# Gated memory on blocks of 64 tokens with its gates in rows, and attention without its last routing copy

## The diff under test

In the memory, a tile of 128 tokens is worked on as two squares of 64 x 64 (one for each sequence) where it was one square of 128 x 128, and the mask's matmul per step is gone. The exponents, the products and the weighing each have twice as many matmuls, of 64 columns and (the last) 64 rows. The gates are computed with the gates on the partitions and 512 tokens in the row: the gate weights, zero-padded to 32 columns, are what TensorE holds, and the tokens stream, once for four groups; the running sum is a scan on VectorE. The mean of a head is taken from the values by GpSimd in the first part, so the centring of the result is gone from VectorE. In the attention, the last predicated copy and its bit are gone; VectorE multiplies the step between neighbours by the positive and by the negative part of the place, and TensorE adds both products.

```diff
-            def gate_products(g):
-                pe.wait_ge(s["q_kept"], g + 1)
-                pe.wait_ge(s["c_kept"], g + 1)
-                if g % 4 == 0 and g:
-                    pe.wait_ge(s["gates_done"], g // 4)
-                for t in range(T):
-                    o = pg[:, (g % 4 * T + t) * 2 * NH:(g % 4 * T + t + 1) * 2 * NH]
-                    pe.matmul(o, qt[:, toks(g, t)], gate_w[:, 0, :], start=True, stop=False)
-                    last = pe.matmul(o, ct[:, toks(g, t)], gate_w[:, 1, :], start=False, stop=True)
+            def gate_products(q):
+                pe.wait_ge(s["q_kept"], 4 * q + 4)
+                pe.wait_ge(s["c_kept"], 4 * q + 4)
+                if q:
+                    pe.wait_ge(s["floor_done"], q)
+
+                pe.matmul(p_in[:, :], later_row[:, :], later[:, :], start=True, stop=False, skip_group_check=True)
+                for k, rows_of in ((0, qt), (1, ct)):
+                    for gate, o in ((0, p_in), (1, p_forget)):
+                        for j in range(4):
+                            last = pe.matmul(o[j * DH:(j + 1) * DH, :], gate_w[:, k, gate, :],
+                                             rows_of[:, (q * 4 + j) * GT:(q * 4 + j + 1) * GT],
+                                             start=(k == 0 and gate == 1), stop=(k == 1), skip_group_check=True)
                 last.then_inc(s["gates_in"], 1)
 
-            def running_sums(q):
-                pe.wait_ge(s["logf_done"], q + 1)
-                if q:
-                    pe.wait_ge(s["msum_done"], q)
-                pe.matmul(pu[:, 0:QC], seq_tri[:, :], logf[:, :], start=True, stop=True)\
-                  .then_inc(s["cs_ready"], 1)
-
-            def turn_u(q):
-                pe.wait_ge(s["u_ready"], q + 1)
-                for k in range(4):
-                    last = pe.transpose(pu[:, k * P:(k + 1) * P], wide_u[:, k, :], const["ident"])
-                last.then_inc(s["ut_ready"], 1)
-
-            def turn_maxima(q):
-                pe.wait_ge(s["m_ready"], q + 1)
-                for k in range(4):
-                    last = pe.matmul(pu[:, k * TH:(k + 1) * TH], mt[:, k * P:(k + 1) * P], back_pick[:, :],
-                                     start=True, stop=True)
-                last.then_inc(s["mt_ready"], 1)
+            def turn_back(q):
+                pe.wait_ge(s["msum_done"], q + 1)
+                for k, rows_of in ((0, u), (1, msum)):
+                    for t in range(T):
+                        o = p_in[:, k * 4 * TH:(k + 1) * 4 * TH].rearrange("p (g t h) -> p t g h", g=4, t=T)[:, t]
+                        last = pe.matmul(o, rows_of[:, t * P:(t + 1) * P], back_pick[:, :], start=True, stop=True)
+                last.then_inc(s["turned_back"], 1)
...
-                pe.matmul(bank_a[:, n % 2], ident_b[:, :], mask[:, :], start=True, stop=False)
+                k = g % 4 * NH + h
                 for t in range(T):
-                    k = t * NH + h
-                    last = pe.matmul(bank_a[:, n % 2, t * P:(t + 1) * P], minus_pick[:, k * P:(k + 1) * P],
-                                     mt_b[:, g * P:(g + 1) * P], start=False, stop=(t == T - 1))
+                    for q in range(2):
+                        at = g // 4 * GT + t * P + q * S
+                        last = pe.matmul(bank_a[q * S:(q + 1) * S, n % 2, t * S:(t + 1) * S],
+                                         minus_pick[:, k * S:(k + 1) * S], mt_b[:, at:at + S], start=True, stop=True)
                 last.then_inc(s["d_ready"], 1)
...
                     for k in (h, h + 1):
                         rows = slice(k * DH, (k + 1) * DH)
-                        last = pe.matmul(product_bank(k)[:, t * P:(t + 1) * P], ct[rows, toks(g, t)], qt[rows, toks(g, t)],
-                                         start=True, stop=True)
+                        for q in range(2):
+                            tok = slice((g * T + t) * P + q * S, (g * T + t) * P + (q + 1) * S)
+                            last = pe.matmul(product_bank(k)[q * S:(q + 1) * S, t * S:(t + 1) * S], ct[rows, tok],
+                                             qt[rows, tok], start=True, stop=True)
                         if t == T - 1:
...
                     at = ((t % 2) * NH + h) * (DH + 1)
-                    last = pe.matmul(sums_bank(t // 2)[:, at:at + DH + 1], cm[:, n % 3, t * P:(t + 1) * P],
-                                     cv[:, g, t, h, :], start=True, stop=True)
+                    for q in range(2):
+                        seq = slice(q * S, (q + 1) * S)
+                        last = pe.matmul(sums_bank(t // 2)[seq, at:at + DH + 1], cm[seq, n % 3, t * S:(t + 1) * S],
+                                         cv[seq, g, t, h, :], start=True, stop=True)
                 last.then_inc(s["pv_done"], 1)
...
-                    cols = slice(t * P, (t + 1) * P)
+                    cols = slice(t * S, (t + 1) * S)
                     last = act.activation(dm[:, n % 2, cols], bank_a[:, n % 2, cols], ACT.Exp,
-                                          bias=u[:, g * T + t, h:h + 1])
+                                          bias=u_tok[:, g, t, h:h + 1])
                 last.then_inc(s["exp_done"], 1)
...
-                pool.tensor_copy(cv[:, g].rearrange("p t h d -> p (t h) d")[:, :, 0:DH],
-                                 c_in[:, g % NC].rearrange("p t (h d) -> p (t h) d", h=NH)).then_inc(s["c_copied"], 1)
+                heads = c_in[:, g % NC].rearrange("p t (h d) -> p (t h) d", h=NH)
+                half = DH // 2
+                pool.tensor_tensor(c_sum[:, g % 2, :, 0:half], heads[:, :, 0:half], heads[:, :, half:DH], ALU.add)
+                pool.drain()
+                while half > 1:
+                    half //= 2
+                    pool.tensor_tensor(c_sum[:, g % 2, :, 0:half], c_sum[:, g % 2, :, 0:half], c_sum[:, g % 2, :, half:2 * half], ALU.add)
+                    pool.drain()
+                pool.tensor_scalar(c_sum[:, g % 2, :, 0], c_sum[:, g % 2, :, 0], 1.0 / DH, None, ALU.mult)
+                pool.drain()
+                pool.tensor_tensor(cv[:, g].rearrange("p t h d -> p (t h) d")[:, :, 0:DH], heads,
+                                   c_sum[:, g % 2, :, 0:1].broadcast_to((P, TH, DH)),
+                                   ALU.subtract).then_inc(s["c_copied"], 1)
...
             def add_bias(q):
-                dve.wait_ge(s["gates_in"], 4 * q + 4)
-                wide = gate_b[:, :].rearrange("p (o k) -> p o k", o=1).broadcast_to((P, 4, T * 2 * NH))
-                dve.tensor_tensor(gates[:, q * 4 * T:(q + 1) * 4 * T, :].rearrange("p (g t) h -> p g (t h)", g=4),
-                                  pg[:, 0:2 * QC].rearrange("p (g k) -> p g k", g=4), wide, ALU.add)
-                dve.drain().then_inc(s["gates_done"], 1)
-
-            def log_forget(q):
+                dve.wait_ge(s["gates_in"], q + 1)
+                dve.tensor_scalar(forget[:, :], p_forget[:, :], gate_b[:, 1:2], None, ALU.add)
+                dve.drain().then_inc(s["forget_done"], 1)
+
+            def maxima(q):
                 dve.wait_ge(s["log_done"], q + 1)
-                dve.scalar_tensor_tensor(logf[:, :].rearrange("p (k h) -> p k h", h=NH),
-                                         gates[:, q * 4 * T:(q + 1) * 4 * T, NH:], 0.0, soft[:, :, :],
-                                         ALU.min, ALU.subtract)
-                dve.drain().then_inc(s["logf_done"], 1)
-
-            def input_minus_sum(q):
-                tiles = slice(q * 4 * T, (q + 1) * 4 * T)
-                run = pu[:, 0:QC]
-                dve.wait_ge(s["cs_ready"], q + 1)
-                dve.tensor_copy(cs[:, q], run)
-                dve.tensor_tensor(u[:, tiles, :], gates[:, tiles, 0:NH], run.rearrange("p (k h) -> p k h", h=NH),
-                                  ALU.subtract)
-                dve.drain()
-
-                for h in range(NH):
-                    dve.tensor_copy(wide_u[:, :, h * DH:h * DH + 3 * T].rearrange("p g (c t) -> p g c t", c=3),
-                                    u[:, tiles, h].rearrange("p (g o t) -> p g o t", t=T, o=1).broadcast_to((P, 4, 3, T)))
-                dve.drain().then_inc(s["u_ready"], 1)
-
-            def maxima(q):
-                dve.wait_ge(s["ut_ready"], q + 1)
-                if q:
-                    dve.wait_ge(s["mt_ready"], q)
-                dve.tensor_tensor_scan(mt[:, :], reset[:, :], pu[:, :], 0.0, ALU.add, ALU.max)
-                dve.drain().then_inc(s["m_ready"], 1)
+
+                dve.scalar_tensor_tensor(soft[:, :], forget[:, :], 0.0, soft[:, :], ALU.min, ALU.subtract)
+                dve.drain()
+                dve.tensor_tensor_scan(cs[:, :], keep[:, :], soft[:, :], 0.0, ALU.mult, ALU.add)
+                dve.drain()
+                dve.scalar_tensor_tensor(u[:, :], p_in[:, :], gate_b[:, 0:1], cs[:, :], ALU.add, ALU.subtract)
+                dve.drain()
+                dve.tensor_tensor_scan(mt[:, :], reset[:, :], u[:, :], 0.0, ALU.add, ALU.max)
```

(134 more changed lines are left out.)

59 lines of the change are left out of this document (27 added, 32 removed).

## The program it belongs to

```python
def _mlstm_forward(q, k, v, ...):                # q = layernorm of x, k = v = ctx (128 sequences of 64 tokens), 4 heads of 32
    igate = gate_input @ ig_kernel + ig_bias      # gate_input = [q, k, v]
    fgate = gate_input @ fg_kernel + fg_bias
    log_fg = jax.nn.log_sigmoid(fg)
    cums = ... cumsum(log_fg) over the 64 tokens
    log_D = where(causal, cums_i - cums_j, -inf) + ig_j
    D = jnp.exp(log_D - max_log_D)
    C = (qh @ kh.T) / sqrt(DH) * D
    normalizer = maximum(abs(C.sum(-1)), exp(-max_log_D))
    h = (C / (normalizer + EPS)) @ vh
    hn = (h - h.mean(-1)) * rsqrt(h.var(-1) + NORM_EPS) * outnorm_weight   # per head

def _cope(query, attn_logits, pos_emb):           # position-dependent part of the attention logits, 16 heads
    gates = jax.nn.sigmoid(attn_logits)
    pos = minimum(reverse_cumsum(gates), NPOS_MAX - 1)
    logits_int = jnp.einsum('hbsd,dn->hbsn', query, pos_emb[0])
    logits_ceil = take_along_axis(logits_int, ceil(pos))
    logits_floor = take_along_axis(logits_int, floor(pos))
    w = pos - floor(pos)
    return logits_ceil * w + logits_floor * (1.0 - w)
```

## Where the time went without the edit

| What | Value |
|---|---|
| time, median of 3 runs | 4705.87 us (4702.13 to 4707.45) |
| profiled execution, own time | 4721.25 us |
| its span in the profile | 4719.4 us |
| busy share of the span | PE 81%, DVE 74%, ACT 56%, POOL 28% |
| attention, 1900 to 3900 us: busy of 2000 us | PE 1735.2, DVE 1861.4, ACT 1461.3, POOL 295.1; granted clock 0.83 |
| second part of m0, 1050 to 1120 us: busy of 70 us | PE 70.0, DVE 37.6, ACT 25.4, POOL 20.4; granted clock 0.50 |
| first part of m1, 3960 to 4020 us: busy of 60 us | PE 57.1, DVE 31.0, ACT 17.4, POOL 16.0; granted clock 0.50 |
| second part of m1, 4080 to 4140 us: busy of 60 us | PE 60.0, DVE 31.2, ACT 21.3, POOL 17.6; granted clock 0.50 |

### One profiled run, no edit

One profiled execution on the slowest core, in us unless ns is written; L12 is line 12 of the kernel. 1 busy time (PEld: TensorE's weight loads), 2 busy tenths in 40 slices (PEclk: granted clock), 3 DMA queues, 4 the chain that ended last, 5 costly groups with the idle time before them and its releaser, 6 DMA issues. The chain is left out here.

```text
span 4719.4 us, 67451 instructions
## 1 busy us (share of the span) xinstructions
PE 3831.9 (81%) x20112; PEld 2475.4 (52%) x20113; DVE 3472.7 (74%) x5378; ACT 2664.0 (56%) x4967; POOL 1322.7 (28%) x996
## 2 busy tenths in 40 slices
PE   2599889799795986888888888888888876995269
PEld 1133333588565983454444444454544546884268
DVE  5799999645443435999999999999999994455733
ACT  2566667233233765776777777777777762331035
POOL 1177776313273003111101111111110102132543
PEclk9799999755577996887888878888888886555579
DMA  1000000411121220000000000000000003011222
GB/s 44 0 0 0 0 0 0 140 32 40 40 71 57 67 79 15 5 10 10 7 9 10 10 10 6 10 10 10 10 7 9 8 3 122 21 37 36 79 87 68
DMA packets 172416, 139.08 MB, mean 29 GB/s; under 512 B 21482, under 2 KB 155515, under 8 KB 171652
## 3 DMA queue, kind: packets, MB, share of 16 engines
q1 hardware_dynamic: 158308, 105.60, 7.5%
q0 software_dynamic: 13824, 29.98, 2.0%
HBM read 84.82 MB, written 51.20 MB: 29 GB/s over the span
## 5 line engine op out<-in xcount | busy, mean ns | idle before, releaser
L2214 DVE COPY_PREDICATED at_tab<-at_bit,at_tab 128x1040 f32<-128x1040 int16 (+5 forms) x384 | 837.5, 2181 | 38.6 <-issue 2.3
L478 POOL TENSOR_TENSOR sc_drive<-sc_num,sc_wx 128x1024 f32<-128x1024 f32 x128 | 452.9, 3538 | 185.9 <-DVE sc_wx L497 109.1
L1924 PE MATMUL at_at<-at_step,all_ident 128*128 128x512 f32 x512 | 264.4, 664 | 84.4 <-DVEq L2234 84.4
L1886 PE MATMUL at_pa<-at_qz,at_kf 32*128 32x512 f32 x512 | 319.2, 1008 | 11.7 <-ACT at_th L2036 5.6
L809 ACT ACTIVATE m_dm<-m_pa,m_u 128x128 f32<-128x128 f32 x512 | 146.3, 368 | 292.9 <-PE m_pa L714 292.9
L1895 PE MATMUL at_pa<-at_tri,at_th 128*128 128x128 f32 x2048 | 266.4, 288 | 51.5 <-ACTq L2045 33.6
L1895 PEld LDWEIGHTS at_pa<-at_tri,at_th 128*128 128x128 f32 x2048 | 253.5, 200 | 101.1 <-issue 61.8
L502 DVE TENSOR_TENSOR_SCAN sc_h<-sc_decay,sc_drive 128x1024 f32<-128x1024 f32 x128 | 291.9, 2280 | 6.6 <-POOL sc_drive L478 6.6
L2098 ACT ACTIVATE at_pr<-at_at,at_mx 128x128 f32<-128x128 f32 x1024 | 271.8, 416 | 30.8 <-DVEq L2204 23.9
L1826 POOL TENSOR_TENSOR at_xb<-at_x_in,at_bo 128x512 f32<-128x512 f32 x16 | 50.1, 3132 | 780.9 <-DVEq L2198 780.9
L1569 ACT ACTIVATE f_hid<-f_pf,f_ws 128x128 f32<-128x128 f32 x840 | 240.7, 369 | 45.8 <-PE f_pf L1522 45.5
(11 more groups left out here) (335 smaller groups left out, 8899.3 us busy)
## 6 DMA issues: line engine op xcount, KB each, us to landing
x<-m_x_in SPq DMA_DIRECT2D x48, 256.0 KB, 2.4
m_x_in<-x SPq DMA_DIRECT2D x48, 256.0 KB, 3.1
f_xr<-xs SPq DMA_DIRECT2D x76, 129.0 KB, 2.0
f_xr<-xs SPq DMA_DIRECT2D x140, 64.0 KB, 1.7
ys<-f_yo SPq DMA_DIRECT2D x136, 64.0 KB, 1.6
m_c_in<-in_ctx SPq DMA_DIRECT2D x32, 256.0 KB
r_x_in<-x SPq DMA_DIRECT2D x32, 256.0 KB, 2.6
W_wt<-in_l0f_cat SPq DMA_DIRECT2D x1, 4624.0 KB, 17.2
```

The costliest lines, as they stand in the source:

```text
L478: pool.tensor_tensor(drive[:, s], num[:, s], wx[:, s], ALU.mult).then_inc(drive_done, 1)
L1886: pe.matmul(pa[:, n % 2].rearrange("p (h q) -> p h q", h=HG), kf[own, c[2], tok_of(c)], qz[own, c[2], :, tok_of(c)], start=True, stop=True ...
L1924: last = pe.matmul(at[:, n * HG:(n + 1) * HG, :], const["ident"], step[:, n * HG:(n + 1) * HG, :], start=False, stop=True, skip_group_chec ...
L2214: dve.copy_predicated(tab[:, c, :, 0:n], bit[:, k % 2, :, 0:n], tab[:, c, :, 1 << k:W])
```

## A guess before measuring

The prediction took TensorE to bound the memory phases (GpSimd's sums then the first parts) and VectorE to be 93% busy in attention; gains of 85, 35 and 30 us sum to 150, giving 4560 us, range 4450 to 4700.

## Measured

Run time went down by 3.9%.

The kernel after takes 4518.47 us (median of 4 runs, 4517.64 to 4519.95), the kernel before 4704.0 us (4 runs): a ratio of 0.9605, 95% interval 0.9589 to 0.9622, 185 us less. The profiled execution of before took 4721.25 us, 17 us over its median, and that of after 4517.64 us, so the two traces differ by 203.6 us, of which some 17 us are not the change's.

A forecast was written before the change was run, and what follows sets the result against it.

The forecast's parts named there:

- a step falls by about 0.65 us: Second part of each memory phase: a step of about 3.6 us falls by 0.65, 85 us over 128 steps.
- nearly as they are: Second part of each memory phase: exponents and the products of q and k (1.0 us a step) hardly change.
- 35 us by gates in rows: First parts of both memory phases: gate matmuls streamed as rows take half or less, giving 35 us for both.
- the premise that TensorE is the bound: First part of m1: TensorE is bound, mostly by gate matmuls, 36.8 us of 110 for each of two inputs.
- GpSimd's sums would then hold the pace: First parts of the memory phases: once the gates are quicker, GpSimd's new sums set the pace; 35 us taken for both.
- 30 us: 64 us of VectorE, less for a fuller TensorE: Attention: VectorE saves 1.0 us a chunk, TensorE gets 4.1 more; 30 us if its clock rises from 0.83.
- The way to the slower side: Attention's clock stays 0.83 (+130 us), small matmuls cost as much per record, memory gains nothing: 4840 us; slower has chance 0.14.
- the sum of 150 us: Whole kernel: the foreseen gain from the memory's second parts, its first parts and attention together, 150 us.

## Afterwards

### Why the prediction was right on the side, and 42 us too high

**Main cause.** The second part of the two memory phases was bound by TensorE, at half clock and without a gap, and the blocks of 64 tokens took its work of a step from 3.61 to 1.89 us. The step went from 3.58 to 2.33 us, the two parts from 458.0 to 297.5 us: 160.5 of the 203.6 us between the traces. That TensorE was the bound is shown by the kernel before without the mask's matmul: the 0.41 us of that matmul came off every step, 52 us in all, with TensorE still full. That VectorE's lighter work was not it is shown by the kernel after with the centring put back on VectorE: 11 us more work in 70 us, as much a step as before the change, and the same 149 us a part. That a part of the weighing's gain comes from two small matmuls running beside each other is shown by doing the four of the first sequence first and then the four of the second: a step's weighing took 1.45 us in place of 1.00, and each part 15 us more. Whether it is their different rows or their different output partitions that lets them do so was not separated.

**The step that failed** is the size of the gain of a step. The prediction said that the mask's matmul (up to 0.6 us) goes and that weighing falls from 2.0 to 1.3, and then that "a step falls by about 0.65 us", 85 us in all. Its own two terms add up to 1.3; the half was taken away without a row for it. Measured from start to start: mask 0.41, weighing 0.70 (from 1.70, not 2.0, to 1.00), and exponents and products, which were left "nearly as they are", 0.14 and 0.47. That is 1.72 us; 0.4 to 0.5 of it became a wait of 1.55 us in every fourth step for the division that frees the bank of the sums, and the step fell by 1.25 us. No reason was given for leaving the products as they were. Their records fell from 0.13 us to 0.033 (32 in 1.06 us), a quarter, at twice the number. Half of that would follow from half the columns, and the other half goes with the two column halves that now alternate; both are argued, not tried.

**The first parts** were to give 35 us by gates in rows; they gave nothing (m0 9.5 us longer, m1 6.7 shorter, 2.8 longer together; against another trace with before's code in them, 14 longer). The gates did get quicker: 32 records of 512 columns for four groups take 4.9 us in m1 (3849.0 to 3853.9; the first records take 1.06 us each and the last 0.59, as the granted clock rose from 0.50 to 1.00), where 64 records of before took 13.6 (0.213 us each), and TensorE's busy time fell from 57.1 to 31.0 of 60 us. The step that failed here is the premise that TensorE is the bound: it was nearly full in that stretch, but over all of m1's first part it was busy for only 92.8 of 119 us and waited 25.8 us for the context's loads, before the change. That GpSimd's sums would then hold the pace was foreseen, and in part it is so: with a plain copy in their place the parts are 12 to 16 us shorter. But even with that copy they would have given only 13 us against before (225.4 for 238.7 us), and only 2 against another trace with before's code in them (227.5). The rest of the gain is lost elsewhere, since even then no engine is full, with transfers at 207 GB/s; what holds it was only argued.

**Attention** was to give 30 us: 64 us of VectorE, less for a fuller TensorE. It gave 34 in the traces and 40 by putting the old attention back, each uncertain by some 10, since the stage differs by up to 10 us between traces with the same attention. VectorE's busy time fell by 56.6 us (0.88 a chunk, foreseen 1.0), and its idle time rose from 146.1 to 168.8. Leaving out TensorE's added matmuls gave back 14 us by the two traces (12 to 21 against other traces of the same attention), so that is where most of the missing part went. The added records take 4.1 us a chunk, as foreseen, but TensorE's busy time rose by only 137.5 / 64 = 2.1 us: the granted clock rose from 0.82 to 0.87 in the stage, and the other records got cheaper. The way to the slower side needed the clock to stay, and it did not; it also needed small matmuls to cost as much per record as large ones, and a record of the weighing fell from 0.21 to 0.06 us.

So the sum of 150 us was made of 85, 35 and 30, and the traces have 160, -3 and 34 (the other 12 of their 203.6 us stand in stretches that the change does not touch). That the total came within 42 us is in part luck: the second parts were priced 75 us too low and the first parts at least 38 too high, and the two errors stood against each other.

### What to carry to other kernels

Where an engine is busy without a gap in a stage, price the change by its records from start to start and add up all the terms; if the sum is then cut, a row has to say why, for example the next wait (here for a bank that another engine frees). A stretch in which an engine is full does not make it the bound of the whole stage: TensorE was busy for 57.1 of 60 us in a stretch of m1's first part, and for 92.8 of the 119 us of all of it. Small matmuls on two independent squares, in different rows and output partitions, should alternate between the squares, since the order alone was worth 0.45 of 1.45 us. Work moved to an engine that looks idle over the whole span has to be priced in the stage where it lands: GpSimd was busy for 28% of the span before, and with the new sums it is busy for 48.5 of 60 us in m1's first part.

### What the runs showed of the hardware

- Records into four column groups ran beside each other: in m1's gates the eight records of `m_p_in` with 1.06 us each, at half clock, took 1.71 us from the first start to that of the next gate's (3849.02 to 3850.73), 0.21 us each.
- TensorE's granted clock rose with its work in attention: 0.82 before, 0.87 with eight more records a chunk, and 0.83 with these left out again. A full TensorE alone does not bring it: in the second part of m0 it was busy for 70 of 70 us at 0.50.
- VectorE and GpSimd got in each other's way. The addition of the residual by VectorE took 0.69 us before and 1.60 after, with the same shape; it now falls on GpSimd's product with the norm's weights, which went from 1.27 to 1.64 us. One such meeting in the timeline of after, and the two rows of all of them, by tile:

```profile
1051.98 0.68 DVE L970 TENSOR_TENSOR m_hb<-m_hb,m_hrstd 128x512 f32<-128x512 f32 x1
1052.15 1.64 POOL L857 TENSOR_TENSOR m_hb<-m_hb,m_norm_w 128x512 f32<-128x512 f32 x1 [2.34 <-ACT m_sq L808]
1052.74 1.60 DVE L974 TENSOR_TENSOR m_x_in<-m_x_in,m_hb 128x512 f32<-128x512 f32 x1
...
L857 POOL TENSOR_TENSOR m_hb<-m_hb,m_norm_w x16: 1264/1642/1719, 1015.6 to 1150.9; 128x512 f32<-128x512 f32 x16
...
L974 DVE TENSOR_TENSOR m_x_in<-m_x_in,m_hb x16: 691/1600/1604, 1024.9 to 1158.2; 128x512 f32<-128x512 f32 x16
```

The Trainium skill (SBUF — State Buffer, "SBUF: two separate sides") has a rule for it: an operation of VectorE with two inputs in SBUF and one of GpSimd that reads SBUF take the shared ports one at a time, and the later one waits. The lengthened instructions here agree with it: GpSimd's product starts while VectorE's multiplication (L970) runs and takes 0.37 us longer than before, and the addition starts while that product runs and ends 0.55 us after it. Whether this cost time was not tried; with the centring put back VectorE had 11 us more work in 70 us and the second part took no longer, so probably none.
